# Mamba stage of a two-layer decoder: softplus as one activation function, projections and SiLUs at other steps, more C products on GpSimd

## The edit

Softplus was Abs, Relu, Exp and Ln on ScalarE and a sum on GpSimd. It becomes one Softplus: for chunk 0 straight from PSUM, for the others an eviction with bias (Identity), and a Softplus over two tiles at a time at steps 10 and 12. The input projections of chunks 2 and 3 move from steps 0 to 3 of the chunk before to steps 14 and 15 of the chunk before that one, and 0 and 1 of the chunk before; their SiLU goes to step 3. The output projections go to steps 2 and 3, one each, the gate's to 4 and 5, B and C's to 6; two of the four gate tiles are now evicted by the SiLU itself. The copy of the last 3 columns (history) moves from VectorE to ScalarE, and the diagonal products of the start go behind the first convolution. Delta is laid out before u. BY_POOL adds up to 25 instead of 19 of 64 tiles per chunk.

```diff
--- before.py
+++ after.py
@@ -344,8 +344,7 @@
             sem("xi_raw_ready"), sem("first_tap"), sem("tapped"), sem("history"), sem("conv_ready"), sem("xi_ready"),
             sem("gate_ready"))
         xi_early = sem("xi_early")
-        xproj, soft_abs, soft_step, soft_ready = sem("xproj"), sem("soft_abs"), sem("soft_step"), sem("soft_ready")
-        relu_done, bc_ready, bc_written = sem("relu_done"), sem("bc_ready"), sem("bc_written")
+        xproj, x_kept, bc_ready, bc_written = sem("xproj"), sem("x_kept"), sem("bc_ready"), sem("bc_written")
         delta_ready, u_ready = sem("delta_ready"), sem("u_ready")
         delta_laid, u_laid = [sem("delta_laid_0"), sem("delta_laid_1")], [sem("u_laid_0"), sem("u_laid_1")]
         LAID = 16 * PACK * 2
@@ -367,7 +366,7 @@
 
             return s // N, s % N // PAIRS_OF_STATES, s % PAIRS_OF_STATES
 
-        BY_POOL = [1, 2, 2, 2, 2, 2, 1, 2, 1, 2, 1, 0, 0, 0, 0, 1]
+        BY_POOL = [2, 2, 2, 2, 1, 2, 1, 2, 2, 2, 1, 1, 1, 1, 1, 2]
 
         def pool_tiles(s):
             return BY_POOL[s % N]
@@ -380,12 +379,23 @@
 
             return rows_laid[s % ROWS], (s // ROWS + 1) * ROW_LAID
 
-        UNITS_AT = {0: [("xi", 0)], 1: [("xi", 1)], 2: [("xi", 2)], 3: [("xi", 3)], 4: [("out", 0), ("out", 1)],
-                    5: [("gate", 0), ("gate", 1)], 6: [("gate", 2), ("gate", 3)], 7: [("bc", 0), ("x", 0)],
-                    8: [("x", 1)], 9: [("x", 2)], 10: [("x", 3)]}
-        CHUNK_OF = {"xi": 1, "bc": 1, "x": 1, "out": -1, "gate": 0}
-        units = [(s, kind, s // N + CHUNK_OF[kind], m) for s in range(STEPS) for kind, m in UNITS_AT.get(s % N, ())
-                 if 0 <= s // N + CHUNK_OF[kind] < NW]
+        def xi_step(k, m):
+
+            return m if k == 1 else (k - 1) * N + m - 2
+
+        def silu_xi_step(k):
+
+            return 5 if k == 1 else (k - 1) * N + 3
+
+        UNITS_AT = {2: [("out", 0)], 3: [("out", 1)], 4: [("gate", 0), ("gate", 1)], 5: [("gate", 2), ("gate", 3)],
+                    6: [("bc", 0)], 7: [("x", 0)], 8: [("x", 1)], 9: [("x", 2)], 10: [("x", 3)]}
+        CHUNK_OF = {"bc": 1, "x": 1, "out": -1, "gate": 0}
+        xi_units = {(xi_step(k, m), "xi", k, m) for k in range(1, NW) for m in range(ND)}
+        units = []
+        for s in range(STEPS):
+            units += sorted(unit for unit in xi_units if unit[0] == s)
+            units += [(s, kind, s // N + CHUNK_OF[kind], m) for kind, m in UNITS_AT.get(s % N, ())
+                      if 0 <= s // N + CHUNK_OF[kind] < NW]
         CTX_AT, CTX_PARTS = 9, 4
         ctx_cols = [slice(-(-S * i // CTX_PARTS), -(-S * (i + 1) // CTX_PARTS)) for i in range(CTX_PARTS)]
 
@@ -393,9 +403,13 @@
 
             _, kind, k, m = units[q]
             return {"xi": (conv_ready, k * ND + m + 1), "out": (x_done, k * 2 + m + 1), "gate": (gate_raw, k * ND + m + 1),
-                    "bc": (bc_ready, k + 1), "x": (relu_done, k * ND + m + 1)}[kind]
+                    "bc": (bc_ready, k + 1), "x": (x_kept, (k - 1) * ND + m + 1)}[kind]
 
         unit_bank = {unit[1:]: work[q % 2] for q, unit in enumerate(units)}
+
+        def delta_at(k, half):
+
+            return PACK * (half + 1) if k == 0 else ND + 2 * (k - 1) + half + 1
 
         early_bank = bank[0:ND]
         early_delta_bank = (bank[4], bank[5], bank[2], bank[3])
@@ -423,9 +437,9 @@
             def lay_channels(k, half):
 
                 before = (k - 1) * N + (half + 1) * PAIRS_OF_STATES
-                for made, source, used, dst, laid in ((u_ready, soft, (dbx_ready, 2 * before), u, u_laid),
-                                                      (delta_ready, pre, (da_ready, ND * before), delta, delta_laid)):
-                    sp.wait_ge(made, k * 2 + half + 1)
+                for made, source, used, dst, laid in (((delta_ready, delta_at(k, half)), pre, (da_ready, ND * before), delta, delta_laid),
+                                                      ((u_ready, k * 2 + half + 1), soft, (dbx_ready, 2 * before), u, u_laid)):
+                    sp.wait_ge(*made)
                     if k >= 1:
                         sp.wait_ge(*used)
                     for i in range(PACK):
@@ -449,7 +463,7 @@
                         sp.wait_ge(laid, NW * LAID)
                     sp.dma_start(g.wk, w["wk_t"].rearrange("(k p) n -> p k n", p=P)).then_inc(g.early_loaded, 16)
                     sp.dma_start(g.ctxT, w["ctx_t"].rearrange("(k p) s -> p k s", p=P)).then_inc(g.early_loaded, 16)
-                if n == 11 and c + 1 < NW:
+                if n == 8 and c + 1 < NW:
                     write_bc(c + 1)
                 if s + ROWS < STEPS:
                     lay_rows(s + ROWS)
@@ -474,16 +488,9 @@
                                    b_out.rearrange("p (o c) -> p o c", o=1).to_broadcast([P, WT, C]),
                                    ALU.add).then_inc(x_biased, 1)
 
-            def find_delta(k, half):
-
-                which = slice(2 * half, 2 * half + 2)
-                pool.wait_ge(relu_done, k * ND + 2 * half + 2)
-                pool.wait_ge(soft_ready, k * ND + 2 * half + 2)
-                pool.tensor_tensor(pre[:, which, :], pre[:, which, :], soft[:, which, :], ALU.add).then_inc(delta_ready, 1)
-
             def find_u(k, half):
                 which = slice(2 * half, 2 * half + 2)
-                pool.wait_ge(delta_ready, k * 2 + half + 1)
+                pool.wait_ge(delta_ready, delta_at(k, half))
                 pool.wait_ge(xi_ready, k + 1)
                 pool.tensor_tensor(soft[:, which, :], pre[:, which, :], xi[:, k % 2, which, :], ALU.mult).then_inc(u_ready, 1)
 
@@ -507,9 +514,8 @@
                                        rows[:, s % ROWS, 1:2, :].to_broadcast([P, mine, W]), ALU.mult
                                        ).then_inc(pool_hc_ready, 1)
 
-            FIND_AT = {11: (find_delta, 0), 12: (find_u, 0), 13: (find_delta, 1), 14: (find_u, 1)}
+            FIND_AT = {11: 0, 13: 1}
             for half in range(2):
-                find_delta(0, half)
                 find_u(0, half)
             for s in range(STEPS + 2):
                 if s < STEPS:
@@ -518,8 +524,7 @@
                     help_with_c(s - 2)
                 c, n = s // N, s % N
                 if n in FIND_AT and c + 1 < NW:
-                    find, half = FIND_AT[n]
-                    find(c + 1, half)
+                    find_u(c + 1, FIND_AT[n])
                 if c == NW - 1 and 0 <= n - CTX_AT - 2 < CTX_PARTS:
                     cols = ctx_cols[n - CTX_AT - 2]
                     pool.wait_ge(ctx_hi_ready, n - CTX_AT - 1)
@@ -531,11 +536,11 @@
             def keep_xi(k, m, out):
 
                 act.wait_ge(xi_projected, k * ND + m + 1)
+                act.wait_ge(history, k + 1)
                 act.activation(xi_raw[:, m, TAPS - 1:], out[:, :], ACT.Identity,
                                bias=b_in[:, m:m + 1]).then_inc(xi_raw_ready, 1)
 
                 act.wait_ge(xi_raw_ready, k * ND + m + 1)
-                act.wait_ge(history, k + 1)
                 act.activation(out[:, :], xi_raw[:, m, 0:W], ACT.Identity, scale=w_conv[:, m, 0:1],
                                bias=b_conv[:, m:m + 1]).then_inc(first_tap, 1)
 
@@ -544,6 +549,11 @@
                 act.activation(gate[:, m, :], out[:, :], ACT.Identity,
                                bias=b_in[:, ND + m:ND + m + 1]).then_inc(gate_raw, 1)
 
+            def keep_history(k):
+
+                act.wait_ge(conv_ready, k * ND + ND)
+                act.copy(xi_raw[:, :, 0:TAPS - 1], xi_raw[:, :, W:W + TAPS - 1]).then_inc(history, 1)
+
             def silu_xi(k):
 
                 act.wait_ge(conv_ready, k * ND + ND)
@@ -551,8 +561,12 @@
 
             def silu_gate(c):
 
-                act.wait_ge(gate_raw, c * ND + ND)
-                act.activation(gate[:, :, :], gate[:, :, :], ACT.Silu).then_inc(gate_ready, 1)
+                act.wait_ge(gate_projected, c * ND + ND)
+                act.wait_ge(gate_raw, c * ND + 2)
+                act.activation(gate[:, 0:2, :], gate[:, 0:2, :], ACT.Silu).then_inc(gate_ready, 1)
+                for m in (2, 3):
+                    act.activation(gate[:, m, :], unit_bank["gate", c, m][:, :], ACT.Silu,
+                                   bias=b_in[:, ND + m:ND + m + 1]).then_inc(gate_raw, 1)
 
             def keep_bc(k, out):
 
@@ -561,22 +575,24 @@
                     act.wait_ge(bc_written, k * 2 * 16)
                 act.activation(bc[:, :], out[0:2 * N, :], ACT.Identity, bias=b_bc[:, 0:1]).then_inc(bc_ready, 1)
 
-            def soft_begin(k, m, out):
+            def first_delta(m, out):
+
+                act.wait_ge(xproj, m + 2)
+                act.activation(pre[:, m, :], out[:, :], ACT.Softplus, bias=b_x[:, m:m + 1]).then_inc(delta_ready, 1)
+
+            def keep_x_projected(k, m, out):
 
                 act.wait_ge(xproj, k * (ND + 1) + m + 2)
 
-                if k >= 1 and m == 0:
+                if m == 0:
                     for laid in (*u_laid, *delta_laid):
```

(67 more changed lines are left out.)

## The computation

```python
x = x + _L0_attn_ref(_layernorm(x), ...)      # this one is changed
...
def _L0_attn_ref(x, W_in, b_in, W_conv, b_conv, W_x, b_x, W_out, b_out, A_log, D):
    xr = x @ W_in.T + b_in                      # 2 x 512 channels
    xi, res = jnp.split(xr, 2, axis=-1)
    xi = silu(causal_conv_4_taps(xi, W_conv) + b_conv)
    proj = xi @ W_x.T + b_x
    delta = jax.nn.softplus(proj[..., :DI])     # DI = 512
    B_ssm, C_ssm = proj[..., DI:DI + N], proj[..., DI + N:]   # N = 16 states
    A = -jnp.exp(A_log)
    dA = jnp.exp(delta[..., None] * A)
    dBx = delta[..., None] * B_ssm[:, :, None, :] * xi[..., None]
    # over the tokens: h = dA * h + dBx; y = sum over n of h * C
    y = y + xi * D
    return (y * silu(res)) @ W_out.T + b_out
```

## Where the time went without the edit

| | |
|---|---|
| time, median of 3 runs | 1541.14 us |
| profiled execution: span of its slowest core (core 2) | 1537.3 us |
| spans of the 8 cores | 1521.4 to 1537.3 us |
| busy over the span | PE 1193.9, DVE 1125.7, ACT 844.2, POOL 532.1 us |
| scans (L698), 256 of them | 307.2 us busy, 1261 ns each |
| B products on POOL (L498), 128 | 298.7 us busy |
| C products on POOL (L506), 76 tiles in 48 instructions | 91.4 us busy |
| C products on DVE (L707), the other 180 tiles in 64 instructions | 104.2 us busy |
| first scan of the loop | at 78.16 us |

### One profiled run, no edit

How to read it: one execution, slowest core, us unless ns; L and a number is a source line. 1 busy time by engine, 2 the same in 40 slices (tenths; PEclk the granted TensorE clock), 3 DMA queues, 4 the chain that set the end, 5 groups by cost and what they waited for, 6 DMA issues and landing times. The chain is left out here.

```text
span 1537.3 us, 19974 instructions; the slowest of 8 cores (1521.4 to 1537.3 us)
## 1 busy us (share of the span) xinstructions
PE 1193.9 (78%) x7488; PEld 492.9 (32%) x7488; DVE 1125.7 (73%) x1433; ACT 844.2 (55%) x1458; POOL 532.1 (35%) x309
## 2 busy tenths in 40 slices
PE   3639679767847568399999999996379999994495
PEld 2212124213213125022222222221257777772133
DVE  6198997898898986967777777745866665653874
ACT  3467756856955725345555555563147665552263
POOL 3388987887988941300000000010510000001101
PEclk9877777889958779579999999997589999997596
DMA  5452452263256217500000000000011020005100
GB/s 130 97 124 67 112 136 57 71 155 79 79 128 173 77 62 169 99 1 1 1 1 1 1 1 1 1 1 9 12 42 42 9 68 5 9 8 130 31 1 7
DMA packets 52505, 84.45 MB, mean 55 GB/s; under 512 B 10568, under 2 KB 31706, under 8 KB 52410
## 3 DMA queue, kind: packets, MB, share of 16 engines
q1 hardware_dynamic: 52410, 83.19, 21.6%
HBM read 60.19 MB, written 6.20 MB: 43 GB/s over the span
## 5 line engine op out<-in xcount | busy, mean ns | idle before, releaser
L1261 ACT ACTIVATE xa_att_probs<-psum 128x512 f32<-128x512 f32 (+1 forms) x468 | 256.3, 594 | 204.2 <-PE psum L1175 204.2
L698 DVE TENSOR_TENSOR_SCAN ssm_h<-psum,ssm_state,ssm_dbx 128x512 f32<-128x512 f32 x256 | 307.2, 1261 | 71.6 <-ACT psum L594 58.1
L498 POOL TENSOR_TENSOR ssm_dbx<-ssm_u,ssm_rows 128x1024 f32<-128x1024 f32 x128 | 298.7, 2358 | 47.3 <-DVE ssm_h L698 39.3
L1310 DVE TENSOR_REDUCE xa_att_tops<-psum 128x2 f32<-128x802 f32 x240 | 229.3, 989 | 94.8 <-PE psum L1132 94.3
L775 PE MATMUL psum<-ssm_h,ssm_sum_states 128*64 128x512 f32 x512 | 176.6, 819 | 149.8 <-DVE ssm_h L707 145.1
L594 ACT ACTIVATE psum<-ssm_delta,ssm_a_neg 128x512 f32<-128x512 f32 x256 | 171.9, 686 | 93.4 <-DVE ssm_h L698 92.9
L1351 POOL TENSOR_TENSOR xnT<-xnT 128x512 f32<-128x512 f32 (+1 forms) x10 | 11.6, 1158 | 492.1 <-DVE xnT L1341 492.1
L1175 PE MATMUL psum<-xa_qs,xa_ks 128*128 128x512 f16 (+2 forms) x520 | 151.1, 372 | 6.1 <-DVE xa_att_tops L1310 4.3
L1197 PE MATMUL psum<-xa_att_probs,xa_att_ones 128*32 128x512 f32 (+3 forms) x1040 | 128.3, 566 | 1.6 <-ACT xnT L1243 1.6
L775 PEld LDWEIGHTS psum<-ssm_h,ssm_sum_states 128*64 128x64 f32 x512 | 39.8, 171 | 274.8 <-DVE ssm_h L707 178.7
L1187 PE MATMUL psum<-xa_att_probs,xa_v 128*32 128x512 f32 (+1 forms) x832 | 111.6, 609 | 0.0
(11 more groups left out here) (273 smaller groups left out, 1898.7 us busy)
## 6 DMA issues: line engine op xcount, KB each, us to landing
ssm_rows<-ssm_bc_rows SPq DMA_DIRECT2D x128, 256.0 KB, 3.9
ssm_u<-early SPq DMA_DIRECT2D x32, 256.0 KB, 5.3
ssm_delta<-early SPq DMA_DIRECT2D x32, 256.0 KB, 6.6
xa_qs<-xa_q_scratch SPq DMA_DIRECT2D x12, 256.0 KB, 11.1
xa_ks<-xa_k_scratch SPq DMA_DIRECT2D x3, 800.5 KB
xa_ks<-context_keys_scratch SPq DMA_DIRECT2D x3, 800.5 KB, 10.6
X<-in_x SPq DMA_DIRECT2D x2, 1024.0 KB, 10.5
early<-in_ctx_t SPq DMA_DIRECT2D x1, 1601.0 KB, 11.4
```

The lines of the kernel that those rows point to most:

```text
L498: pool.tensor_tensor(dbx[:, s % 2, i:i + 2, :], u[:, half, i:i + 2, :], rows[:, s % ROWS, 0:1, :].to_broadcast([P, 2, W]), ALU.mult).then_ ...
L698: dve.tensor_tensor_scan(h[:, s % HS, i, :], da_bank[(s * ND + i) % DA][:, :], dbx[:, s % 2, i, :], state[:, at:at + 1], ALU.mult, ALU.add ...
L1261: act.activation(probs[0:rows, at % PROBS, i * TOGETHER:(i + 1) * TOGETHER, :].rearrange("p h q -> p (h q)"), score_place(n)[0:rows, :], A ...
L1310: dve.tensor_reduce(tops[:, pair, qt, :, c], out[:, :, 0:width], AX_X, ALU.max).then_inc(freed, 1)
```

## Expected

It took PE to bound one slice of the Mamba loop and DVE and GpSimd the rest, with a serial start. 1541 minus 22 (four chunks) minus 14 (start) gave 1505 us, range 1488 to 1523.

## On the chip

The kernel needs nearly the same time, 0.43% less.

The changed kernel takes 1531.98 us (median) against 1539.19 us for the kernel before, measured side by side. The ratio is 0.9957, with a 95% interval of 0.994 to 0.9975: 0.4% faster. The forecast was 1505 us, with a range of 1488 to 1523. In some executions the cores of one die have a lower granted clock and take 1 to 8% longer; the ratios leave these executions out.

A forecast was written before the change was run, and what follows sets the result against it.

The forecast's parts named there:

- TensorE's full stretch: Mamba state loop, slice with gate and x projections: PE busy 39.38 of 40 us, could fall 5 to 6 us a chunk.
- A chunk then takes about 113 us, four chunks gain 22: Mamba state loop: about 113 us a chunk, near DVE's and GpSimd's work; 22 us saved over four chunks.
- The last chunk gains less: Last of the four Mamba chunks: a smaller gain than the others, included in the 22 us; no size of its own.
- Six tiles moved relieve VectorE by 0.58 us each: State loop, each chunk: six C product tiles leave DVE at 0.58 us each; GpSimd gains them at 1.2 us each.
- The start is 14 us shorter: Serial start of the Mamba stage, before the first scan: all on the path, 14 us saved once.
- its four parts: Mamba start: convolution about 4 us earlier, softplus 7.5 to about 2.7, GpSimd sum of 2.34 gone, delta before u 4.
- The shorter softplus and the missing sum: Mamba start: ACT's 7.5 us become about 2.7 for two softplus and a table load; the 2.34 us sum goes.
- delta first: Mamba start: delta copied before u, so the first scan at 78.16 stops waiting for delta; 4 us.
- The other side: State loop: loaded GpSimd and lower-clocked PE delay scans, 64 steps 0.6 us longer each, about 1565 us; slower 0.04.

## Looking back

### Why the prediction was wrong

**The main cause.** The forecast was 36 us, and 7 came. The change does relieve the middle of a chunk and shorten the start. But at each of the three changes of chunk the engines now wait for the DMA copy that lays out u (delta times x, the input of the B products) for the next chunk; the forecast had put this wait at nothing. With nothing changed but the copies of delta and u for the first half of a chunk's steps, issued one step earlier and ahead of the row copies, the changed kernel took 1512.1 us instead of 1532.0, a ratio of 0.983 to the kernel before instead of 0.996. In the kernel before, the same kind of edit sent u 6 us earlier and gave 1537.4 us against 1536.7, nothing: there u landed in time.

VectorE, which makes the scans, shows where the time of a chunk goes. The table has the second of the four chunks of 16 steps (chunk 1), in us, as means of the eight cores; small gaps are left out.

| chunk 1 | length | VectorE busy | waits for dA from ScalarE | waits for B products from GpSimd |
|---|---|---|---|---|
| before | 123.6 | 113.0 | 9.9 | 0 |
| after | 120.1 | 108.5 | 4.6 | 6.3 |
| after, copies issued earlier | 114.4 | 108.4 | 4.7 | 0.9 |

The change took 4.5 us of VectorE's work and 5.3 us of waiting away, and waits for B products put 6.3 back, 5.5 of them in step 15, for the late u.

**What made the copy late.** First, the added C products. In these kernels SyncE issues its copies in program order: it lays the rows of a later step only once GpSimd is done with the old rows, and the copies of delta and u stand behind that. GpSimd had no C product in steps 11 to 14 and now has one in each. On core 7 its product of step 12 ended at 173.7 us, and the copies left 16.7 us behind the scans of that step, where it had been 9.0. Second, u now stands behind delta, 3.5 us more. A scan needs both, so the later of the two counts; at the first change of chunk, as medians of the cores:

| | later of delta and u leaves, us behind the scans of step 12 | step 15, us | time, as a ratio to the kernel before |
|---|---|---|---|
| kernel before | 12.4 | 6.9 | 1 |
| kernel before, 25 C products | 19.6 | 10.4 | 1.006 |
| changed kernel | 20.2 | 13.2 | 0.996 |
| changed, 19 C products | 12.9 | 9.1 | 0.985 |
| changed, u ahead of delta | 20.1 | 11.4 | 0.989 |
| changed, copies issued earlier | 6.2 | 8.6 | 0.983 |

In the changed kernel 2.3 us of step 15 is a convolution that stood elsewhere before. The C products move the copies by 7 us in either kernel. Each of the three edits of the changed kernel brings back a large part of the loss, and all three shorten the same step, so their gains don't add; no run has two of them in all chunks. The 25 products alone made the kernel before slower (1547.2 us).

**Step by step:**

- *TensorE's full stretch comes down towards the work of VectorE and GpSimd, 5 to 6 us a chunk.* The size came, but the limit was mostly another, so that is in part luck. In the middle chunks of the kernel before VectorE waited 9.7 and 9.9 us for ScalarE's dA and at most 0.4 for TensorE itself. Steps 4 and 5 went from 20.4 to 12.2 us: 3.7 of it is VectorE's own work moved out, the rest a wait for Exps that stood on ScalarE behind a SiLU with two table loads (4.5 us) and copies out of PSUM, of which 0.8 to 3.5 us was waiting for TensorE. The stretch that looked full was read on one core at a granted clock of 0.80; another core had 33.4 of 40 us there at 0.96, and the changed kernel still has one of 40 in 40 us, at 0.79 on core 3.
- *A chunk then takes about 113 us, four chunks gain 22.* Wrong, and this is the step that failed. It summed busy times of engines, and no copy stood in the sum. Measured chunks: 118.6, 120.1, 120.1 and 122.4 us after, against 118.4, 123.6, 122.9 and 115.8: no gain. With u in time the first three were 115.0, 114.4 and 112.3, so the missing term was the place of the copies in SyncE's order and u's 6.5 us from last issue to landing. They would have gained 23 us, and the last chunk lost 6.5 even then.
- *The last chunk gains less.* Wrong in sign: it lost 6.6 us. VectorE was busy 3.3 us less there, but waited 11.6 us for TensorE instead of 4.2 and 5.5 for GpSimd instead of 2.3 (means of the cores). The C products cost 4.8 of such a loss when added alone to the kernel before, and 6.0 came back when they were put back in every chunk; put back in the last chunk alone, with the early copy, they gave only 1.9. How the loss of this chunk comes about in full stays open.
- *Six tiles moved relieve VectorE by 0.58 us each.* The size was right, 0.53 measured. The worth was not: a tile on GpSimd also holds its row buffer longer, and through it every copy behind it on SyncE. As a whole the move cost about 16 us (ratio 0.9957 against 0.9851 with 19 C products).
- *The start is 14 us shorter* (its four parts, 4, 4.8, 2.3 and 4, make 15.1). The first scan came 5.4 us earlier (77.6 to 72.2; all times here are means of the eight cores). The convolution did start 5.5 us earlier, but the first SiLU only 1.3: ScalarE first copies all four input tiles out of PSUM and then loads its table. By the first copy of an x projection out of PSUM, 51.4 before and 51.3 after, nothing of it was left. The shorter softplus and the missing sum were worth 8.6 us, more than the 7.1 forecast: u was begun at 52.7 instead of 61.3. But its copy now stands behind that of delta. It was issued 5.3 us earlier and landed 1.2 us earlier, where delta landed 10.9 earlier; before, the scan had waited for delta, now it waits for u. The 4 us given to "delta first" were none: with u first again the first scan came at 72.8 us.
- *The other side* had named GpSimd's load as the danger, by way of longer steps throughout and a lower clock. The danger was in that move, but not there: the steps 12 and 14 did get shorter, 6.9 to about 6.4 us, and one step in sixteen got 6 to 7 us longer. With exactly the same work on GpSimd, and the copies issued earlier, the kernel ran in 1512.1 us.

### What to carry to other kernels

When work moves to an engine, ask which buffers it then frees later and what stands behind those in an in-order DMA queue: one product of 1.26 us a step on GpSimd held the copies of delta and u back by 7 us. A plan made from busy times must also hold the copies, with their place in the queue and the time to landing: here a copy could leave 6 us earlier for no gain, and leaving 7 us later lengthened its step by 3.5. A busy engine is not yet the limit; look at what the engine that makes the scans waits for, on more than one core. Look at each change of chunk by itself; the time of single steps, scan to scan, showed at once what no sum over the stage did.

### What the hardware showed that was not expected

The four diagonal products on VectorE cost 9.3 us before and 0.9 us after, the same instructions on the same data. Groups by form, of the kernel before and of the one after:

```profile
L714 DVE TENSOR_SCALAR ssm_diag_d<-ident,ssm_d_skip 128x128 f32<-128x128 f32 x4 | 9.3, 2382 | 0.0
```

```profile
L733 DVE TENSOR_SCALAR ssm_diag_d<-ident,ssm_d_skip 128x128 f32<-128x128 f32 x4 | 0.9, 281 | 0.0
```

Before, they ran beside four additions on GpSimd; the timeline of core 2 has the two engines at the same time for the same length:

```profile
27.21 9.29 DVE L714 TENSOR_SCALAR ssm_diag_d<-ident,ssm_d_skip 128x128 f32<-128x128 f32 x4
```

```profile
27.11 9.30 POOL L473 TENSOR_TENSOR X<-X,xnT_own 128x1024 f32<-128x1024 f32 x4 [1.69 <-DMA ssm_d_skip<-in_d]
```

After the change they run when GpSimd is idle, and in their old place a smaller product of the same kind (128x64) takes 2.19 us where it had taken 0.18. So each seems to wait for one GpSimd instruction to end. The history copy that left VectorE fits this: it took 0.17 us at the start of the kernel before, with GpSimd idle, and up to 1.80 in the loop; on ScalarE it takes 0.19. The Trainium skill says the same on the page "SBUF — State Buffer", in the section "SBUF: two separate sides": VectorE in a 2-port mode and GpSimd share one pair of ports, and whoever starts first keeps it for the whole instruction. The trace agrees, with products of 2.38 us beside additions of 2.36. The scans showed nothing of the kind, 1261 and 1262 ns on average before and after, with more C products on GpSimd beside them.

One Softplus on ScalarE took 1058 ns for 128x1024 and 686 ns for 128x512, as much as one of the activations that it replaces; a table load is 1283 ns.
